# New places for the text steps and for the filler products in a fused embedding kernel

**Trace summary.** The page is one execution under the profiler, slowest core; times in us unless marked ns, Lnnn a source line. Parts: engine busy times, 40 slices in busy tenths (PEclk is TensorE's granted clock), DMA queues, the critical chain, the costliest instruction groups (busy, mean ns, idle before and its releaser), DMA issues.

```text
span 183.7 us, 3067 instructions; the slowest of 8 cores (178.5 to 183.7 us)
## 1 busy us (share of the span) xinstructions
PE 167.2 (91%) x1143; PEld 122.8 (67%) x1143; DVE 104.6 (57%) x284; ACT 72.0 (39%) x147; POOL 25.6 (14%) x56
## 2 busy tenths in 40 slices
PE   7776999999999799699899989999999999999981
PEld 5454688887987345287767677676567677777751
DVE  3278955578405987624776667776854314333342
ACT  2341145734374036280221080224355654555500
POOL 6014002100202102400103211422220000000000
PEclk9999699999999999966999999999999999999997
DMA  4739999970000000000000000000000000000001
GB/s 70 175 87 268 338 337 280 320 280 4 4 2 0 0 4 0 0 0 2 4 0 2 0 4 0 0 2 0 4 0 0 4 0 0 0 4 0 0 0 33
DMA packets 5226, 10.21 MB, mean 56 GB/s; under 512 B 1155, under 2 KB 1988, under 8 KB 5212
## 3 DMA queue, kind: packets, MB, share of 16 engines
q1 hardware_dynamic: 4948, 9.94, 18.0%
q10 hardware_dynamic: 232, 0.04, 0.2%
q0 software_dynamic: 32, 0.04, 0.1%
HBM read 9.87 MB, written 0.15 MB: 55 GB/s over the span
## 4 chain that ended last, share of the span: by engine, by line
PE 66%; DVE 14%; issue 8%; ACT 5%; POOL 3%; DVEq 2%; POOLq 1%
PE ps L541 60%; PE ps L538 6%; ACT L1043 2%; DVE tx_n L1330 1%; POOL tx_rs L461 1%; DVE lqbd L1349 1%; POOLq L448 1%; DVE la L1358 1%; DVE fnm L1435 1%; DVE lo L1371 1%; DVEq L1273 1%; DVE tkbd L1521 0%; DVE tx_st L1236 0%; DVE tx L1564 0%; DVE fp L1446 0%
## 5 line engine op out<-in xcount | busy, mean ns | idle before, releaser
L541 PE MATMUL ps<-warm 128*128 128x252 bf16 (+2 forms) x137 | 28.0, 312 | 1.3 <-POOL warm L434 1.3
L1139 ACT ACTIVATE hid<-ps,cols 128x296 f32<-128x296 f32 x32 | 15.8, 506 | 13.2 <-PE ps L541 13.2
L541 PEld LDWEIGHTS ps<-warm 128*128 128x128 bf16 x137 | 14.0, 108 | 7.0 <-issue 2.5
L541 PE MATMUL ps<-y_all,w 128*128 128x296 f32 x64 | 17.2, 414 | 0.0
L541 PE MATMUL ps<-hid,w 128*128 128x296 f32 x64 | 17.1, 412 | 0.0
L541 PE MATMUL ps<-v_tok,probT 128*128 128x65 f32 x128 | 16.2, 270 | 0.2
L541 PEld LDWEIGHTS ps<-v_tok,probT 128*128 128x128 f32 x128 | 15.6, 192 | 1.1 <-issue 0.6
L541 PEld LDWEIGHTS ps<-y_all,w 128*128 128x128 f32 x64 | 12.0, 190 | 4.0 <-DVE y_all L1455 0.4
L1066 ACT ACTIVATE probT<-ps 128x512 f32<-128x512 f32 x16 | 9.3, 590 | 12.6 <-PE ps L541 12.6
L541 PEld LDWEIGHTS ps<-hid,w 128*128 128x128 f32 x64 | 11.7, 190 | 3.3
L1298 DVE TENSOR_REDUCE nmax<-ps 128x1 f32<-128x512 f32 x16 | 10.6, 680 | 3.0 <-PE ps L541 2.9
(11 more groups left out here) (286 smaller groups left out, 308.2 us busy)
## 6 DMA issues: line engine op xcount, KB each, us to landing
w<-in_w SPq DMA_DIRECT2D x16, 256.0 KB, 9.4
txt_w<-in_txt_w SPq DMA_DIRECT2D x3, 768.0 KB, 13.6
lin_w<-in_lin_w SPq DMA_DIRECT2D x1, 640.0 KB, 13.0
txt_w<-in_txt_w SPq DMA_DIRECT2D x1, 512.0 KB, 13.6
rows<-in_rows SPq DMA_DIRECT2D x1, 423.5 KB
ffn_w<-in_ffn_w SPq DMA_DIRECT2D x1, 260.0 KB, 11.6
tok_w<-in_tok_w SPq DMA_DIRECT2D x2, 128.0 KB, 3.6
xT<-in_xT SPq DMA_DIRECT2D x1, 256.0 KB, 4.8
```

The lines of the kernel that those rows point to most:

```text
L541: return pe.matmul(dst, lhsT, rhs, start=start, stop=stop, skip_group_check=True)
L1139: act.activation(hid[:, e % 2, f, :], ps[:, (0, 1, TA, TB)[f], 0:NALL], ACT.Gelu_apprx_tanh, bias=col("eb", e * EK + f)).then_inc(S["gelu" ...
```

**Starting point.**

- time, median of 3 runs: 186.68 us (185.66 to 186.71)
- the profiled execution: 185.64 us, span of its slowest core (core 0) 183.7 us
- spans of the 8 cores: 178.5 to 183.7 us
- PE busy: 167.2 us (91%), 1143 matmuls
- DVE, ACT, POOL busy: 104.6 us (57%), 72.0 us (39%), 25.6 us (14%)
- chain that ended last: PE 66%, DVE 14%, issue 8%, ACT 5%, POOL 3%
- products with `warm`: 137 matmuls, first at 1.3, last at 144.4 us

**Task.**

```python
def reference(x, x_txt, mask, ...):
    # image tokens: x is (4, 512, 64, 2); four attentions with 8-wide keys, 512 tokens
    ecg_out = attn(ecg@w4, pcg@w5, pcg@w6) + alpha * attn(ecg@w1, ecg@w2, ecg@w3)
    pcg_out = attn(pcg@w10, ecg@w11, ecg@w12) + gamma * attn(pcg@w7, pcg@w8, pcg@w9)
    h_img = concatenate([ecg_out, pcg_out], -1)                 # (4, 512, 128)
    # text: x_txt is (4, 77); 4 transformer layers, 8 heads, causal, width 128, FF 512
    t = item_emb[x_txt] + pos_emb[:77]
    for l in range(4):
        t = t + attention(layer_norm(t)) @ Wo[l] + bo[l]
        t = t + gelu(layer_norm(t) @ W1[l] + b1[l]) @ W2[l] + b2[l]
    h = concatenate([h_img, layer_norm(t)], 1)                  # (4, 589, 128)
    # causal linear attention over image and text, 8 heads, elu + 1 features
    h = h + linear_attention(layernorm(h)) @ W_out.T
    # causal attention of the first 512 and all 589 rows, then 8 dense experts, gated
    y = attention(layernorm(layernorm(h))) @ Wo
    out = sum_e softmax(y @ gate_W + gate_b)[e] * (gelu(y @ W1[e] + b1[e]) @ W2[e] + b2[e])
    return h + out
```

**Change tried.** The two tables get new numbers; no step and no helper changes. The named fillers are 43 places with 253 units where there were 49 with 148; the 18 units inside `project` stay. On TensorE the first text layer's steps go from behind 6 to 24 image steps to behind 10 to 32, the second's from 30 to 49 to 37 to 51, the third's from 51 to 60 to 53 to 67, the fourth's from 63 to 72 to 69 to 76; the last six steps stand behind nearly the same counts.

```diff
 KEEP_WARM = {
-    ('scores', 0): 3, ('scores', 2): 4, ('scores', 3): 2, ('scores', 4): 12, ('scores', 5): 3, ('scores', 7): 1, ('t_scores', 0): 1, ('max_rows', 0): 1, ('t_turn_a', 0): 8, ('turned', 0): 3, ('values', 0): 1,
-    ('values', 1): 1, ('values', 2): 1, ('values', 3): 1, ('values', 4): 1, ('values', 5): 1, ('t_project', 1): 1, ('values', 6): 1, ('values', 7): 1, ('t_turn_a', 1): 2, ('values', 8): 4, ('t_values', 1): 1,
-    ('values', 9): 1, ('values', 10): 1, ('values', 11): 1, ('values', 12): 1, ('values', 13): 1, ('values', 14): 2, ('values', 15): 1, ('t_turn1', 2): 1, ('t_project', 2): 4, ('t_scores', 2): 13, ('lin_keys', 0): 5, ('lin_scores', 0): 3, ('lin_turn_out', 3): 4, ('x_project', 0): 3, ('x_scores', 0): 3,
-    ('x_project_out', 0): 5, ('f_turn_keys', 1): 6, ('f_scores', 0): 3, ('x_f_kv', 0): 4, ('f_turn_probs', 0): 5, ('x_f_lengths', 0): 1, ('x_f_turn_keys', 0): 6, ('x_f_scores', 0): 3, ('f_turn_probs', 2): 8,
-    ('f_values', 3): 1, ('gate', 0): 2, ('up', 0): 6
+    ('scores', 1): 4, ('scores', 2): 12, ('scores', 4): 12, ('scores', 5): 4, ('scores', 6): 9, ('scores', 7): 2, ('max_rows', 0): 8, ('turned', 0): 3, ('t_turn_a', 0): 1, ('t_turn_b', 0): 3, ('turned', 8): 5,
+    ('t_turn1', 1): 2, ('values', 8): 6, ('turned', 10): 2, ('t_down', 1): 7, ('lin_turn', 0): 33,
+    ('lin_keys', 0): 9, ('t_turn_a', 2): 11, ('lin_out', 0): 2, ('lin_state', 0): 4, ('t_turn_b', 2): 2,
+    ('lin_scores', 2): 2, ('t_project', 3): 1, ('lin_state', 2): 1, ('t_down', 3): 2, ('lin_turn_out', 3): 11,
+    ('f_kv', 0): 6, ('x_out', 0): 22, ('x_turn_out', 0): 3, ('x_project_out', 0): 3, ('f_turn_keys', 1): 2,
+    ('f_scores', 0): 4, ('x_f_kv', 0): 10, ('f_turn_probs', 0): 4, ('f_scores', 2): 1, ('x_f_lengths', 0): 2,
+    ('x_f_turn_keys', 0): 12, ('x_f_scores', 0): 3, ('f_values', 0): 1, ('f_turn_probs', 2): 15,
+    ('f_turn_probs', 3): 2, ('gate', 0): 4, ('up', 0): 1
 }
 
 
 TEXT_AFTER = {
-    "tensor": (6, 7, 9, 10, 12, 12, 15, 21, 21, 24, 30, 32, 34, 36, 38, 38, 41, 46, 46, 49, 51, 51, 51, 53, 56, 56, 58,
-        59, 59, 60, 63, 63, 64, 66, 67, 67, 69, 72, 72, 72, 77, 77, 77, 79, 81, 83, 83, 89, 89, 90, 91,
-        91, 96, 99),
-    "scalar": (1, 1, 1, 1, 1, 5, 5, 8, 9, 10, 11, 11, 15, 15, 17, 17, 18, 20, 20, 24, 24, 24, 25, 25, 25, 25, 26, 26,
-        27, 28, 28, 30, 35, 35, 37, 39, 41, 42),
-    "vector": (5, 9, 11, 11, 12, 13, 15, 16, 21, 22, 26, 28, 28, 36, 36, 36, 36, 36, 36, 37, 39, 39, 41, 41, 41, 41,
-        43, 44, 45, 46, 46, 48, 49, 49, 50, 53, 53, 54, 56, 56, 58, 61, 66, 66, 67, 69, 69, 69, 71, 73),
-    "pool": (7, 7, 7, 15, 15, 18, 19, 21, 22, 23, 26, 27, 27),
+    "tensor": (10, 11, 14, 17, 21, 21, 24, 30, 30, 32, 37, 38, 39, 41, 43, 44, 46, 51, 51, 51, 53, 54, 58, 59, 61, 61,
+        63, 65, 67, 67, 69, 69, 71, 72, 72, 72, 73, 76, 76, 76, 80, 80, 81, 82, 83, 84, 85, 89, 89, 91,
+        91, 91, 96, 99),
+    "scalar": (1, 2, 2, 3, 5, 7, 7, 11, 11, 12, 12, 12, 17, 17, 18, 21, 24, 24, 24, 25, 25, 26, 26, 26, 26, 26, 27, 27,
+        29, 29, 29, 31, 36, 36, 36, 39, 41, 42),
+    "vector": (11, 12, 13, 17, 17, 17, 20, 22, 27, 28, 29, 31, 31, 32, 35, 36, 36, 39, 39, 40, 41, 42, 43, 44, 45, 45,
+        49, 49, 50, 51, 51, 52, 53, 53, 53, 56, 57, 58, 61, 61, 63, 64, 66, 66, 67, 69, 69, 69, 71, 73),
+    "pool": (6, 6, 6, 11, 16, 18, 20, 21, 22, 25, 26, 27, 27),
 }
```

**Outcome.** The edit cost 5.2% of the run time.

| | before | after |
|---|---|---|
| time, median | 186.17 us (185.46 to 186.71, 4 runs) | 196.04 us (195.89 to 196.47, 4 runs) |
| ratio after to before | | 1.0522, 95% interval 1.0484 to 1.0561: slower |
| profiled execution, span of its slowest core | 185.64, 183.7 us | 195.89, 193.9 us |
| spans of the 8 cores | 178.5 to 183.7 us | 187.4 to 193.9 us |
| matmuls on `warm`, their busy time | 137, 28.0 us | 204, 38.2 us |

The page of after (slowest core, core 2): busy time per engine, the granted clock in 40 slices of 4.85 us, and the filler's group (busy, mean ns | idle before).

The account below looks back on a forecast made before the run. The prediction took TensorE, fed by the three other engines, and its clock as what bounds the kernel. Its terms: 186.7 - 5.2 (clock) - 2 (text later) + 1 (filler) = 180.5 us, range 175.5 to 186.0.

Parts of the forecast that it names:

- The text layers start later, so that token attention gets through sooner; I take 2 us for it: Text layers' places (layer 0 after all scores): later text lets token attention through sooner, text and image ending together; minus 2 us.
- Minus 5.2 us, the drop of the clock gone on most cores: TensorE, mostly 78 to 87 us on core 0: filler ahead of that stretch removes the clock drop on most cores; minus 5.2 us.
- 1 us of the extra filler reaches the path: TensorE filler: 105 more units, 12.7 us in all, fall mostly into waits; plus 1 us on the path.
- The experts keep their time: Experts, from 142 us on: PE-bound, so their time stays the same.
- The way to the other side that was named: Filler before steps with ready inputs: half of 12.7 us on the path, clock still falls on one core; 191 us.

**Why the prediction was wrong.**

The main cause of the slower time is the new place of the text's steps. The four text layers and the steps that follow them are the chain that ends last; with the new orders this chain runs some 8 to 10 us late from layer 2 on, and a core that keeps its clock (a mean granted clock of 0.994 or more) goes from 178.5 to 187.4 us. The orders do most of this and not the filler: layer 2's first transpose starts at 55.5 to 58.6 us on the cores of before, at 56.4 to 61.0 us with only the new filler, at 66.1 to 70.3 us with only the new orders, and at 64.7 to 67.0 us with both.

- "The text layers start later, so that token attention gets through sooner; I take 2 us for it": this step failed, in sign and size. The image did get ahead, by 4.5 us at the third lin_scores on a core with full clock, but the end followed the text: layer 2 started 8.4 us later, x_turn, the text's first product behind its layers, 8.2 us, the experts 8.8 us. The prediction said itself that text and image end together, and took no price for a delay of the text. With the orders of after and the filler of before, cores at a mean clock of 0.966 to 0.973 took 190.4 and 191.2 us, and before 182.5 us.
- The delay isn't in one place. With only the front (layers 0 and 1) put back as before, cores at full clock took 186.3 us, against 187.9 after and 179.3 before: the text was on time there, but its next step stood behind the image's products, 4.2 us with its input ready. With only the rest put back, cores at 0.977 to 0.983 took 186.7 us, before 181.4: there the image waits for the late text. With layers 0 to 2 put back, and layer 3, the text's last steps and the filler beside them as in after, cores at that clock took 190.7 and 191.2 us: the rate of layer 3's norm stood behind the image's on POOL, which was idle, for 9.4 us, and the filler there made 0.6 us. So each part, late by itself, costs most of the loss, and the parts don't add up.
- "Minus 5.2 us, the drop of the clock gone on most cores": the mechanism was half right. The stretch from 78 to 87 us ran at 1.00, and 13 of after's 32 cores kept 0.994 or more, 11 of before's 88. But each run had cores with 0.974 or less, and the slowest sets the time: core 2 with a drop at 104 to 116 us took 193.9 us, core 3 without one 187.4 us; core 2 was 2.3 us late before that (layer 0 at 19.9 and 17.6 us), so the drop is worth some 4.2 us. The term gained nothing for the kernel's time. It was also too large: of the 5.2 us between cores 0 and 4 of before, 1.7 us stood there before any clock was lost (layer 0 at 15.9 and 14.2 us).
- "1 us of the extra filler reaches the path": right in sign, and too small. With 18 units ahead of lin_turn instead of 33 the way from layer 1's second transpose to the experts was 1.6 us shorter; from x_turn to the experts after needs 31.1 us, before 30.5, 0.6 us more with more filler there. That makes about 2.2 of the 8.9 us; the rest, some 6.7 us, is an estimate for the places from these rows. With the orders of before the same filler costs more: lin_turn came at 66.1 to 72.0 us for 61.4 to 64.5, and the kernel took 195.25 us. So putting back the orders alone, with the new filler left in, does not bring the old time back.
- "The experts keep their time": right, 39.0 us from the first product to the end before, 39.1 us after.
- The way to the other side that was named (191 us: half of the filler on the path and the clock falling on one core) had the fall of the clock right and the main term wrong.

What stays open: the orders of after weren't timed with no filler on the path and a full clock at once, so the split between places and filler is from stages of the traces.

**What to carry to other kernels.**

Where two chains are merged into one fixed order on each engine and both are needed for what follows, first find which of the two ends last, by the start of the same instructions in both versions. Here any part of this chain that was set behind the other one cost most of the loss by itself (5.3 to over 9 us), also by its place on an idle engine, and a lead of 4.5 us of the other chain bought nothing at the end. Read a tuned order and its filler as one thing: the new filler in the old orders delayed lin_turn by about 5 us (195.25 us for the kernel), and the old filler in the new orders went with a mean clock of 0.89 to 0.95 (206.91 us). To value a new order, compare a core that kept its clock with one that kept it, since otherwise a moved clock drop hides what the order did.

**What the runs showed of the hardware.**

On core 2 of after the drop of the clock comes behind a stretch with many short waits: PE was busy for 3.08 of the 4 us from 100 to 104 us, at a granted clock of 1.00, and the clock was 0.50 from 108 to 112 us, with PE busy all the time there. Such a stretch doesn't decide it: at the same place of the program all eight cores were busy for 3.08 of 4 us, and in the 4 us behind it three of them (2, 4 and 5) were granted 0.62 to 0.67 and the other five 1.00. What sets the three apart no run here shows. In these stretches only the levels 1.0 and 0.50, and means across a change, are seen; the Trainium skill's "TensorE: Matmul & The Clock Gate", Part 1, says that the gate has these two levels, and this trace agrees.

An operation on DVE can take three times as long beside one on POOL. In after, the normalising of tx_n takes 0.33 us with POOL idle and 0.47 us beside POOL's tx_res alone. It takes 1.47 us where POOL's lqbd follows tx_res at once: twice on each of the eight cores of after, once on each of before. On core 0 of after it ended at 85.40, lqbd at 85.32. DVE, then POOL:

```profile
83.93 1.47 DVE L1333 TENSOR_SCALAR tx_n<-tx,tx_mv,tx_rs 77x128 f32<-77x128 f32 x1 [0.66 <-POOL tx_rs L464]
```

```profile
83.86 0.45 POOL L509 TENSOR_TENSOR tx_res<-tx,rows 77x128 f32<-77x128 f32 x1
84.28 1.04 POOL L481 TENSOR_TENSOR lqbd<-lq,cols 128x512 f32<-128x512 f32 x1
```

The Trainium skill's "SBUF — State Buffer", section "Who interferes with whom", says that such an operation on DVE can need the ports that it shares with POOL, and that the second to start then waits for the first. These rows agree as far as tx_n began behind POOL's tx_res and ended just after lqbd, 1.00 us later than it would have in 0.47 us. Not all of that was lost: PE then stood idle for 0.29 us and had done the image's products until then. The second time is layer 3's first norm, with the new orders under either filler and with the old orders under neither.
